# Layer 3 attention: order of TensorE's work in the 17 chunks that also prepare keys or values

## The chip, the cores and the metric

The kernel runs on the 8 cores of one Trainium2 chip. Each core works on two of the 16 batches, and no core sends anything to another. The metric is the device time of one execution in microseconds (us), that of the slowest core.

## The reference, cut to what matters

Four gated cross-attention layers, each with a feed-forward layer behind it, run over 56 tokens per batch, with 1500 context rows as keys and values. Layer 3 is the one that matters here. Its softmax runs over the 56 queries (axis 1), not over the keys, and it has two sets of keys and values made from the same context:

```python
K1p = K1 @ Wk1 + bk1
K2p = K2 @ Wk2 + bk2
V1p = K1p @ Wv1 + bv1
V2p = K2p @ Wv2 + bv2
K_ = jnp.concatenate([_split_heads(K1p), _split_heads(K2p)], axis=1)
V_ = jnp.concatenate([_split_heads(V1p), _split_heads(V2p)], axis=1)
scores = jnp.einsum('bqd,bkd->bqk', Q_, K_) / np.sqrt(DIM).astype(np.float32)
A = jax.nn.softmax(scores, axis=1)
out = Q_ + jnp.einsum('bqk,bkd->bqd', A, V_)
```

Keys are values' input: V is computed from the projected K.

## The kernel before, in words

`layer3_attention` handles a core's 2 batches x 2 sets = 4 sets of keys, each in 12 chunks of 125 keys: 48 chunks in all. Engines run their own instruction streams in program order and meet at semaphores. Every engine has one loop over m, and in its iteration m does several steps, each for a chunk that lies some iterations back (`TURN_LAG, SHIFT_LAG, FOLD_LAG, SUM_LAG, INV_LAG, SCALE_LAG, PV_LAG = 1, 1, 3, 4, 5, 6, 8`):

- TensorE (PE): `scores(m)` (L2558, 8 products into PSUM), a piece of the next set if iteration m has one, `turn(m - 1)` (L2582, two small products that transpose the negated maxima), `weigh(m - 8)` (L2605, the products of probabilities and values, the "products with values"; four column strips of 32), `subtract(m - 1)` (L2591, which takes the maxima off the scores in PSUM).
- VectorE (DVE): the maxima (L2660), their two bf16 parts (L2668, L2673; the second releases the turning), sums (L2679) and reciprocals (L2685) of earlier chunks, and the copy of a piece of values (L2417).
- ScalarE (ACT), in this order within an iteration: the copy of a piece of keys out of PSUM (`move_keys`, L2381), the copy of the turned maxima (`move_turned`, L2630), the exponential (`exp`, L2638), and up to two roundings of key pieces (`round_keys`, L2392).
- GpSimd (POOL): folding (L2723), scaling of values (L2733), rests of keys (L2399). SyncE queues the DMAs that lay rounded keys into rows (L2409).

The next set is prepared in three pieces of keys (one fp32 product each, L2363) and three of values (four fp32 products each, L2374), all through one PSUM bank. Two lists fix in which iterations:

```python
KEYS_AT = [[max(CHUNKS * (n - 1) - 1, 1) + 2 * i for i in range(C.PIECES)] for n in range(B * SETS3)]
VALUES_AT = [[CHUNKS * (n - 1) + 5 + 2 * i for i in range(C.PIECES)] for n in range(B * SETS3)]
```

So pieces of keys fall into iterations 1, 3, 5, 11, 13, 15, 23, 25, 27, and pieces of values into 5, 7, 9, 17, 19, 21, 29, 31, 33: 17 iterations, one of them (5) with both. Weighing starts at iteration 8, so iterations 1, 3, 5 and 7 have a piece and no weighing. `scores(12)`, the first of the second set, waits for the DMAs that lay that set's keys.

Of the kernel before, what the change touches and what calls it, by code (L numbers as in the profile page):

```python
# [2451 lines left out]
def layer3_attention(k, scope, C):  # L2452
# [9 lines left out]
    PER, TOTAL = SETS3 * CHUNKS, B * SETS3 * CHUNKS  # L2462
    RING, FOLD_RING, SLOTS_S, SLOTS_P = 9, 4, 2, 3

    TURN_LAG, SHIFT_LAG, FOLD_LAG, SUM_LAG, INV_LAG, SCALE_LAG, PV_LAG = 1, 1, 3, 4, 5, 6, 8
# [24 lines left out]
    with nc.Block() as block:  # L2490
        @block.tensor
        def _(pe):
            pe.wait_ge(C.pack_in, 16)
            pe.matmul(ps[:, 5, 0:TOK], w["Wq_rows"], k.xnT[:, 0:TOK], start=True, stop=True).then_inc(q_done, 1)
            pe.matmul(ps[:, 4, 0:TOK], w["Wq"], k.xnT[:, 0:TOK], start=True, stop=True).then_inc(q_done, 1)
            C.values(pe, 0, 1)
            pe.wait_ge(q_split, 1)
            tile = lambda t: ps[:, Q_BANK + t // (HT // 2), t % (HT // 2) * TOK:(t % (HT // 2) + 1) * TOK]
            pick_products(pe, k, [q[:, part, :] for part in range(PARTS)], tile).then_inc(q_picked, 1)
# [33 lines left out]
    KEYS_AT = [[max(CHUNKS * (n - 1) - 1, 1) + 2 * i for i in range(C.PIECES)] for n in range(B * SETS3)]  # L2533
    VALUES_AT = [[CHUNKS * (n - 1) + 5 + 2 * i for i in range(C.PIECES)] for n in range(B * SETS3)]

    def pieces_at(steps, m, lag=0):

        return [(n, steps[n].index(m - lag)) for n in range(1, B * SETS3) if m - lag in steps[n]]

    with nc.Block() as block:  # L2540
# [12 lines left out]
        @block.tensor  # L2553
        def _(pe):
            def products(m, t):

                b, n, c, at = m // PER, m // CHUNKS, chunk(m), t % (HT // 2)
                return pe.matmul(slot_banks(m)[:, t // (HT // 2), at * TP:(at + 1) * TP],  # L2558
                                 C.kx[:, n % SETS3, t, c * CH:c * CH + 128], qx[:, b, t, :],
                                 start=(at == 0), stop=True, skip_group_check=True)  # L2560

            def scores(m):

                if chunk(m) == 0:
                    pe.wait_ge(C.kx_in[m // CHUNKS], C.LAYS)
                if m == 0:
                    pe.wait_ge(qx_ready, 2)
                elif m == 1:

                    pe.wait_ge(qx_ready, 2 * B)  # L2570
                elif m >= SLOTS_P:

                    pe.wait_ge(exped, m - SLOTS_P + 1)
                for t in range(HT):
                    ins = products(m, t)
                ins.then_inc(s_done, 1)

            def turn(m):

                pe.wait_ge(low_ready, m + 1)  # L2580
                for a in range(2):
                    ins = pe.matmul(ps[0:2 * HEADS, slot(m) + a, TURN_AT:TURN_AT + TURN_COLS], minus[:, m % FOLD_RING, :],  # L2582
                                    ident16[0:CH, a * TURN_COLS:(a + 1) * TURN_COLS], start=False, stop=True,
                                    skip_group_check=True)
                ins.then_inc(top_turned, 1)

            def subtract(m):

                pe.wait_ge(top_moved, m + 1)
                for a in range(2):  # L2590
                    ins = pe.matmul(heads(slot_banks(m)[:, a, :]),  # L2591
                                    minus_T[:, m % SLOTS_S].rearrange("p a n -> p (a n)"),
                                    own_head[:, a * HEADS // 2:(a + 1) * HEADS // 2, :], start=False, stop=True,
                                    skip_group_check=True)
                ins.then_inc(sub_done, 1)

            def weigh(m):

                b, j = m // PER, m % PER
                if j == 0 and b > 0:  # L2600

                    pe.wait_ge(o_done, 2 * b - 1)
                pe.wait_ge(C.vs_ready, m + 1)
                for g in range(GROUPS):
                    ins = pe.matmul(ps[32 * g:32 * g + 32, O_BANK, 0:GQ], vs[:, m % RING, 32 * g:32 * g + 32],  # L2605
                                    pr[:, m % RING, g * GQ:(g + 1) * GQ], start=(j == 0), stop=(j == PER - 1))
                ins.then_inc(pv_done, 1)

            for m in range(TOTAL + PV_LAG):
                if m < TOTAL:  # L2610
                    scores(m)
                if m == 0:
                    C.values(pe, 0, 2)
                for n, piece in pieces_at(KEYS_AT, m):
                    C.keys(pe, n, piece)
                for n, piece in pieces_at(VALUES_AT, m):
                    C.values(pe, n, piece)
                if TURN_LAG <= m < TOTAL + TURN_LAG:
                    turn(m - TURN_LAG)
                if m >= PV_LAG:  # L2620
                    weigh(m - PV_LAG)
                if SHIFT_LAG <= m < TOTAL + SHIFT_LAG:
                    subtract(m - SHIFT_LAG)
# [270 lines left out]
```

## Time and profile before

| | |
|---|---|
| median of 3 runs | 588.38 us (586.61 to 589.93) |
| the profiled execution | 579.48 us |
| its span on the slowest core (core 3) | 577.7 us |
| spans of all cores | 569.6 to 577.7 us |
| busy on core 3 | PE 403.2, DVE 387.4, ACT 280.0, POOL 211.3 us |
| the loop over chunks on core 3 | from 432.22 us (first scores) |

The span runs from the first to the last instruction of one core; the time holds some 1.8 us more. The loop over chunks takes about a fifth of the span (it ends near 550 us), and each iteration takes 1.7 to 2.8 us. Times in the rows below are counted from the start of the span of core 3.

### The profile page before, as it was taken

The page shows a single profiled execution, that of the slowest core. Times are in us where ns is not written, and L with a number is a line of the kernel's source. Part 1 is how long each engine was busy: PE and PEld are TensorE (multiplying, and loading weights), DVE is VectorE, ACT ScalarE, POOL GpSimd, SP SyncE. Part 2 cuts the span into 40 slices and gives each one's busy share as a digit, 9 for nine tenths or more (in the row PEclk, how much of TensorE's full clock was granted, in tenths as well). Part 3 has the DMA queues.
Part 4 walks back from the last instruction along what each step waited for, and adds up shares of the span by engine and source line. Part 5 has one row for each costly group of instructions (what it writes and reads, how often), then busy time and mean ns, then how long its engine had stood idle before and what let it go on. Part 6 is the DMA issues. An engine that isn't in the chain of part 4 may idle for free. (4 is left out here: it accounts for less than half of the span.)

```text
span 577.7 us, 10171 instructions; the slowest of 8 cores (569.6 to 577.7 us)
## 1 busy us (share of the span) xinstructions
PE 403.2 (70%) x3785; PEld 267.6 (46%) x3785; DVE 387.4 (67%) x961; ACT 280.0 (48%) x470; POOL 211.3 (37%) x211
## 2 busy tenths in 40 slices
PE   4796979985415887975826589973646768787733
PEld 1553665663213564754823367851443435353311
DVE  2722683675665897774569968646436879899955
ACT  1744442422422876863432459655335565655521
POOL 9020360720000421400009901006805879787820
PEclk9878695675555898895955789995669999999976
DMA  8600038084001053074972000004260716060000
GB/s 225 160 1 2 1 78 163 6 176 136 1 1 54 2 136 79 1 152 152 272 193 61 0 3 23 2 1 167 49 154 1 185 30 161 1 161 2 3 0 4
DMA packets 13500, 43.32 MB, mean 75 GB/s; under 512 B 1806, under 2 KB 2046, under 8 KB 13452
## 3 DMA queue, kind: packets, MB, share of 16 engines
q1 hardware_dynamic: 13452, 42.68, 28.9%
q8 instruction: 30, 0.49, 0.4%
q14 instruction: 18, 0.15, 0.1%
HBM read 23.61 MB, written 0.06 MB: 41 GB/s over the span
## 5 line engine op out<-in xcount | busy, mean ns | idle before, releaser
L2660 DVE TENSOR_REDUCE ps<-ps 125x16 f32<-125x896 f32 x48 | 52.5, 1093 | 14.0 <-PE ps L2558 13.8
L2638 ACT ACTIVATE probs<-ps 125x896 f32<-125x896 f32 x48 | 44.0, 917 | 30.9 <-PE ps L2591 30.9
L2723 POOL TENSOR_TENSOR folded<-probs 125x448 f32<-125x448 f32 x48 | 54.4, 1135 | 2.6 <-ACT probs L2638 1.6
L2591 PE MATMUL ps<-own_head,minus_top_T 128*128 128x448 bf16 x96 | 26.5, 358 | 17.4 <-ACT minus_top_T L2630 17.4
L773 POOL TENSOR_TENSOR scores<-scores,inverse 128x448 f32<-128x448 f32 x16 | 16.3, 1018 | 57.4 <-DVE inverse L729 57.3
L1652 ACT ACTIVATE parts_region<-parts_region,xn_T 112x1500 f32<-112x1500 f32 x16 | 24.8, 1548 | 20.2 <-DVE xn_T L1732 20.1
L1726 DVE CUSTOM_DVE_ANT_0 l1a_logits<-ps,l1a_mask 112x1000 f32<-112x1000 f32 (+1 forms) x32 | 28.7, 934 | 8.0 <-PE ps L1550 7.8
L1550 PE MATMUL ps<-k_rows,l2a_q_blocks 128*112 128x500 bf16 x48 | 22.2, 462 | 16.3 <-DVE xn_T L1726 13.7
L1286 POOL TENSOR_SCALAR tok_tmp<-scratch 128x500 f32<-128x500 f32 x6 | 3.6, 602 | 79.3 <-ACT scratch L1185 79.3
L1652 ACT ACTIVATE l1a_logits<-l1a_logits,xn_T 112x1500 f32<-112x1500 f32 x16 | 24.8, 1550 | 15.2 <-DVE xn_T L1732 15.1
L2679 DVE TENSOR_REDUCE sums<-folded 125x16 f32<-125x448 f32 x48 | 29.1, 605 | 0.3 <-POOL folded L2723 0.3
L383 ACT ACT_TABLE_LOAD x17 | 21.8, 1283 | 15.2 <-PEq L1519 10.9
L2558 PE MATMUL ps<-q_blocks,k_rows 128*128 128x112 bf16 x384 | 26.7, 213 | 3.4 <-PEq L2490 1.8
L528 PE MATMUL ps<-ctx,l0a_pack 128*32 128x320 f32 x256 | 22.3, 511 | 9.6 <-DMA ctx<-in_ctx 8.2
L2558 PEld LDWEIGHTS ps<-q_blocks,k_rows 128*128 128x128 bf16 x384 | 23.4, 98 | 12.2 <-DMA k_rows<-k_parts 2.0
L1726 DVE CUSTOM_DVE_ANT_0 parts_region<-ps,l2a_fside,l2a_row_floor 112x1000 f32<-112x1000 f32 x16 | 20.1, 1259 | 12.9 <-PE ps L1552 12.6
L1667 ACT ACTIVATE l1a_probs_T<-ps 125x448 f32<-125x448 f32 x48 | 22.9, 542 | 11.9 <-PE ps L1565 11.8
L2605 PE MATMUL ps<-probs,v_scaled 125*32 125x224 f32 x384 | 27.6, 361 | 1.3 <-POOL v_scaled L2733 1.3
L665 ACT ACTIVATE scores<-scores 128x448 f32<-128x448 f32 x16 | 9.2, 576 | 38.8 <-DVE scores L719 38.8
L370 PE MATMUL ps<-const_pack,scratch 112*128 112x112 f32 x22 | 6.2, 398 | 29.5 <-DVE scratch L338 26.9
L1667 ACT ACTIVATE l2a_probs_T<-ps 125x448 f32<-125x448 f32 x48 | 22.9, 543 | 7.9 <-PE ps L1565 7.9
L1565 PEld LDWEIGHTS ps<-const_pack,parts_region 112*125 112x125 f32 x192 | 25.2, 202 | 2.8 <-issue 1.3
(400 smaller groups left out, 1115.2 us busy)
## 6 DMA issues: line engine op xcount, KB each, us to landing
k_rows<-parts_region SPq DMA_DIRECT2D x24, 375.0 KB, 7.1
k_rows<-k_parts SPq DMA_DIRECT2D x24, 375.0 KB, 5.9
l2a_fside<-in_fside SPq DMA_DIRECT2D x8, 656.2 KB, 20.3
parts_region<-in_ctxT SPq DMA_DIRECT2D x4, 750.0 KB, 6.4
experts<-in_experts SPq DMA_DIRECT2D x6, 384.0 KB, 5.2
ctx<-in_ctxT SPq DMA_DIRECT2D x2, 750.0 KB, 7.6
l1a_mask<-in_mask SPq DMA_DIRECT2D x2, 656.2 KB, 15.6
l2a_mask<-in_mask SPq DMA_DIRECT2D x2, 656.2 KB, 7.0
```

Source lines behind the costliest of these rows:

```text
L528: ins = pe.matmul(ps[STRIP_ROWS * j:STRIP_ROWS * (j + 1), fill_banks(n) + c, 0:cols], wt[:, at:at + STRIP_ROWS], src[:, j * cols:(j + 1) * ...
L1565: ins = pe.transpose(ps[0:CH, T_BANK + g, j * TP:(j + 1) * TP], lg[:, t % 4, c * CH:(c + 1) * CH], k.ident[0:TP, 0:TP])
L1652: act.activation(lg[:, t % 4, :], lg[:, t % 4, :], ACT.Exp, bias=neg[:, u, t:t + 1], accum_out=sums[:, u, t:t + 1]).then_inc(p_ready, 1)
L1667: act.activation(pT[:, t // 2 % 2, g * GT:(g + n) * GT, t % 2 * TP:(t % 2 + 1) * TP].rearrange("p (g j) n -> p g j n", g=n), ps[0:CH, T_BA ...
L1726: v.tensor_tensor_reduce(by_bank(lg[:, t % 4, part_keys(i)], i), score_banks(i), by_bank(add[:, part_keys(i)], i), 1.0, low[:, u:u + 1] if ...
L2558: return pe.matmul(slot_banks(m)[:, t // (HT // 2), at * TP:(at + 1) * TP], C.kx[:, n % SETS3, t, c * CH:c * CH + 128], qx[:, b, t, :], st ...
L2591: ins = pe.matmul(heads(slot_banks(m)[:, a, :]), minus_T[:, m % SLOTS_S].rearrange("p a n -> p (a n)"), own_head[:, a * HEADS // 2:(a + 1) ...
L2605: ins = pe.matmul(ps[32 * g:32 * g + 32, O_BANK, 0:GQ], vs[:, m % RING, 32 * g:32 * g + 32], pr[:, m % RING, g * GQ:(g + 1) * GQ], start=( ...
L2638: act.activation(pr[:, m % RING, :].rearrange("p (a n) -> p a n", a=2), slot_banks(m)[0:CH], ACT.Exp).then_inc(exped, 1)
L2660: v.tensor_reduce(top(m).rearrange("p (a h) -> p a h", a=2), slot_banks(m)[0:CH].rearrange("p a (h q) -> p a h q", q=S), X, ALU.max).then_ ...
L2679: v.tensor_reduce(sums[:, m % RING, :], folded[:, m % FOLD_RING, :].rearrange("p (h q) -> p h q", h=HEADS), X, ALU.add).then_inc(sum_done, 1)
L2723: pool.tensor_tensor(folded[:, m % FOLD_RING, :].rearrange("p (h q) -> p h q", h=HEADS), z[:, :, 0:S // 2], z[:, :, S // 2:S], ALU.add).th ...
```

## The change

In an iteration with a piece of the next set, TensorE's order becomes scores, weigh, turn, piece, subtract; before it was scores, piece, turn, weigh, subtract. Iterations without a piece keep theirs. No instruction is added, removed or resized, and no other engine's program changes.

```diff
                 if m == 0:
                     C.values(pe, 0, 2)
+                prepared = pieces_at(KEYS_AT, m) + pieces_at(VALUES_AT, m)
+                if prepared and m >= PV_LAG:
+                    weigh(m - PV_LAG)
+                if TURN_LAG <= m < TOTAL + TURN_LAG:
+                    turn(m - TURN_LAG)
                 for n, piece in pieces_at(KEYS_AT, m):
                     C.keys(pe, n, piece)
                 for n, piece in pieces_at(VALUES_AT, m):
                     C.values(pe, n, piece)
-                if TURN_LAG <= m < TOTAL + TURN_LAG:
-                    turn(m - TURN_LAG)
-                if m >= PV_LAG:
+                if not prepared and m >= PV_LAG:
                     weigh(m - PV_LAG)
                 if SHIFT_LAG <= m < TOTAL + SHIFT_LAG:
                     subtract(m - SHIFT_LAG)
```

TensorE's rows of iteration 11 (a piece of keys, L2363) and of the scores behind it, before:

```order
L2558 MATMUL ps<-q_blocks,k_rows 128x112 x8
L2363 MATMUL ps<-ctx,l3a_pack 128x500
L2582 MATMUL ps<-ident,minus_top 32x64 x2
L2605 MATMUL ps<-probs,v_scaled 32x224 x4
L2591 MATMUL ps<-own_head,minus_top_T 128x448 x2
```

The same iteration on TensorE now:

```order
L2558 MATMUL ps<-q_blocks,k_rows 128x112 x8
L2605 MATMUL ps<-probs,v_scaled 32x224 x4
L2582 MATMUL ps<-ident,minus_top 32x64 x2
L2363 MATMUL ps<-ctx,l3a_pack 128x500
L2591 MATMUL ps<-own_head,minus_top_T 128x448 x2
```

The piece of keys moved from right behind the scores to right ahead of the subtraction, behind the weighing and the turning. Iterations 13, 15, 23, 25 and 27 read alike, and iterations 9, 17, 19, 21, 29, 31 and 33 have L2374 (four products of values) in the place of L2363.

TensorE's rows of iteration 5, which has both pieces (L2363 and L2374) and no weighing yet, before:

```order
L2558 MATMUL ps<-q_blocks,k_rows 128x112 x8
L2363 MATMUL ps<-ctx,l3a_pack 128x500
L2374 MATMUL ps<-l3a_pack,k_T 125x128 x4
L2582 MATMUL ps<-ident,minus_top 32x64 x2
L2591 MATMUL ps<-own_head,minus_top_T 128x448 x2
```

And now:

```order
L2558 MATMUL ps<-q_blocks,k_rows 128x112 x8
L2582 MATMUL ps<-ident,minus_top 32x64 x2
L2363 MATMUL ps<-ctx,l3a_pack 128x500
L2374 MATMUL ps<-l3a_pack,k_T 125x128 x4
L2591 MATMUL ps<-own_head,minus_top_T 128x448 x2
```

The turning moved ahead of both pieces. ScalarE's rows of an iteration with a piece of keys are the same before and now: the copy of the piece, the copy of the turned maxima, the exponential, and the roundings.

```order
L2381 ACTIVATE k_T<-ps,l3a_pack 128x500
L2630 ACTIVATE minus_top_T<-ps 32x128
L2638 ACTIVATE probs<-ps 125x896
L2392 ACTIVATE k_parts<-k_T 128x500
L2392 ACTIVATE k_parts<-k_rest 128x500
```

Nothing moved here; the copy of the keys still stands ahead of the copy of the turned maxima.

## Rows read from the trace of the kernel before

**Rows 1.** The page: the span, and each engine's busy time, share and instructions.

```profile
span 577.7 us, 10171 instructions; the slowest of 8 cores (569.6 to 577.7 us)
PE 403.2 (70%) x3785; PEld 267.6 (46%) x3785; DVE 387.4 (67%) x961; ACT 280.0 (48%) x470; POOL 211.3 (37%) x211
```

**Rows 2.** Waits, 465 to 506 us: who waited for whom, total us, times, longest.

```profile
PE ps L2591 <- ACT minus_top_T L2630: 8.7, 13, 1.2
DVE ps L2660 <- PE ps L2558: 6.6, 8, 2.1
ACT k_T L2381 <- PE ps L2363: 1.9, 5, 0.4
```

**Rows 3.** Timeline, iterations 13 and 14: start us, us, engine, line, operation [idle before].

```profile
466.48 0.56 PE L2558 MATMUL ps<-q_blocks,k_rows 128*128 128x112 bf16 x8
466.88 1.06 PE L2363 MATMUL ps<-ctx,l3a_pack 128*128 128x500 f32 x2
467.87 0.20 PE L2582 MATMUL ps<-ident,minus_top 125*32 125x64 bf16 x1
467.98 0.68 ACT L2381 ACTIVATE k_T<-ps,l3a_pack 128x500 f32<-128x500 f32 x1 [0.38 <-PE ps L2363]
468.55 0.25 ACT L2630 ACTIVATE minus_top_T<-ps 32x128 bf16<-32x128 f32 x1
468.86 0.55 PE L2591 MATMUL ps<-own_head,minus_top_T 128*128 128x448 bf16 x2 [0.38 <-ACT minus_top_T L2630]
...
470.77 0.61 ACT L2392 ACTIVATE k_parts<-k_rest 128x500 bf16<-128x500 f32 x1
471.59 0.55 PE L2591 MATMUL ps<-own_head,minus_top_T 128*128 128x448 bf16 x2 [1.24 <-ACT minus_top_T L2630]
```

**Rows 4.** Timeline, iteration 17 (a piece of values) and 18.

```profile
478.06 1.10 DVE L2660 TENSOR_REDUCE ps<-ps 125x16 f32<-125x896 f32 x1 [0.68 <-PE ps L2558]
478.89 0.20 PE L2582 MATMUL ps<-ident,minus_top 125*32 125x64 bf16 x1
...
479.48 0.55 PE L2591 MATMUL ps<-own_head,minus_top_T 128*128 128x448 bf16 x2
479.87 0.56 PE L2558 MATMUL ps<-q_blocks,k_rows 128*128 128x112 bf16 x8
480.35 0.20 PE L2582 MATMUL ps<-ident,minus_top 125*32 125x64 bf16 x1
480.42 0.55 PE L2605 MATMUL ps<-probs,v_scaled 125*32 125x224 f32 x5
...
481.70 0.55 PE L2591 MATMUL ps<-own_head,minus_top_T 128*128 128x448 bf16 x2 [0.73 <-ACT minus_top_T L2630]
```

**Rows 5.** Timeline, iteration 23: its piece of keys, and the maxima of chunk 22.

```profile
490.69 1.06 PE L2363 MATMUL ps<-ctx,l3a_pack 128*128 128x500 f32 x2
...
491.17 0.17 DVE L2673 SCALAR_TENSOR_TENSOR minus_top<-ps,minus_top 125x16 bf16<-125x16 f32 x1
```

**Rows 6.** Timeline, iteration 1 (first two rows) and iteration 5 (last two).

```profile
434.62 0.17 DVE L2673 SCALAR_TENSOR_TENSOR minus_top<-ps,minus_top 125x16 bf16<-125x16 f32 x1
434.65 1.08 PE L2363 MATMUL ps<-ctx,l3a_pack 128*128 128x500 f32 x2 [0.55 <-DVE v L2417]
...
448.04 0.23 PE L2582 MATMUL ps<-ident,minus_top 125*32 125x64 bf16 x2
448.63 0.55 PE L2591 MATMUL ps<-own_head,minus_top_T 128*128 128x448 bf16 x2 [0.36 <-ACT minus_top_T L2630]
```

**Rows 7.** Timeline: the scores of chunk 12.

```profile
465.01 0.57 PE L2558 MATMUL ps<-q_blocks,k_rows 128*128 128x112 bf16 x8 [1.61 <-DMA k_rows<-k_parts]
```

**Rows 8.** Timeline: maxima in iteration 20, and the turning of iteration 33.

```profile
485.34 1.09 DVE L2660 TENSOR_REDUCE ps<-ps 125x16 f32<-125x896 f32 x1
...
517.76 0.20 PE L2582 MATMUL ps<-ident,minus_top 125*32 125x64 bf16 x1 [0.28 <-DVE minus_top L2673]
```

**Rows 9.** Windows: stretch, us, busy us (instructions) of each engine, PEclk, DMA.

```profile
490.00:506.00 16.00, 11.66 (x127) 5.51 (x128) 13.53 (x35) 10.97 (x20) 12.77 (x16) 1.00 0.00 2
```

## The prediction

> **What bounds the kernel now.** The page comes first [rows 1]: no engine is busy for more than 70% of the span, so waits decide, and they have to be read in the stretch that the change touches, the loop over chunks of layer 3. The view of waits over the middle of that loop [rows 2] says what TensorE waits for: the subtraction (L2591) stood idle 13 times for ScalarE's copy of the turned maxima (L2630), 8.7 us in all, and VectorE's maxima (L2660) stood idle 8 times for scores. So through much of this stretch a ring of TensorE and ScalarE sets the pace, and VectorE follows it.
>
> The timeline shows the ring in an iteration with a piece of keys [rows 3]. Scores start at 466.48, the piece of keys at 466.88, the turning at 467.87. ScalarE does not start the copy of the turned maxima then: its program has the copy of the keys (L2381) first, it starts that at 467.98, and L2630 follows at 468.55. The subtraction starts at 468.86, after 0.38 us in which TensorE was idle. From the start of the piece to the subtraction it is 468.86 - 466.88 = 1.98 us, and this whole stretch is piece, copy of keys, copy of maxima. The turning and the weighing stand beside it, not in it. That is the point on which everything below rests. In the iteration behind it, ScalarE has the exponential and two roundings ahead of the next L2630 (the second rounding starts at 470.77, the subtraction at 471.59 after 1.24 us idle), so that iteration starts from the subtraction and hands any delay on.
>
> **Pieces of keys with a weighing (iterations 11, 13, 15, 23, 25, 27).** The piece now starts behind the weighing and the turning, and ScalarE's two copies start after the piece, as before. The iteration grows by what those two take on TensorE ahead of the piece. The rows show the pair in the other order [rows 4]: scores at 479.87, turning at 480.35, so 0.48 from one to the other; the pair's modelled end is 481.70 - 0.73 = 480.97, 0.62 after the turning began. A piece after scores starts 0.40 behind them (466.88 - 466.48), although the scores' modelled end lies 0.56 behind their start, so the next matmul starts some 0.16 ahead of a modelled end. The piece would then start 0.48 + 0.62 - 0.16 = 0.94 after the scores in place of 0.40: **0.54 us later**. Lower bound: the four strips run side by side, and the last five records together last 0.55, so with perfect overlap about 0.55 - 0.16 = 0.39. Upper bound, with no overlap at the modelled end: 0.48 + 0.62 - 0.40 = 0.70. I take 0.54, which comes from the same instructions in the same loop.
>
> Whether the piece's weights load under the products ahead of it matters too. The trace shows that they can: the piece of keys in iteration 13 started 0.16 us ahead of the scores' modelled end, with its weights in place [rows 3], although both use all rows of the array; by this the price stays 0.54. "TensorE: Matmul & The Clock Gate" of the Trainium skill, in Part 3 on packing small matmuls, has it the other way: a weight load overlaps with running matmuls only where it goes to other rows of the array. By that rule the piece's loads would stand in the open behind the pair, and the sum would be that of the first rival below; this trace disagrees with it.
>
> Iteration 11 counts for nothing: behind it the scores of chunk 12 wait 1.61 us for the DMAs that lay the second set's keys [rows 7], and 0.54 fits into that. Iteration 23 is different, as the turning meets a wait there. The maxima of chunk 22 are ready at 491.17 + 0.17 = 491.34, and the piece of keys had started at 490.69 [rows 5]. VectorE was not waiting for scores in this part of the loop (its maxima have no idle time ahead of them [rows 8]), so both move by the same earlier delay. The turning starts some 0.06 after the maxima are ready (the like wait is in [rows 8]), and about 0.1 later the piece: 491.50 - 490.69 = **0.81 us**; bounds 0.75 and 0.97. Iterations 13, 15, 25 and 27 cost 0.54 each, **2.16 us** together (1.56 to 2.80). What is queued behind the moved piece is its copy on ScalarE, the copy of the maxima, the exponential and the roundings, and VectorE's maxima of the next chunk but one, which already waited for TensorE 0.68 us at 478.06 [rows 4]. Nothing there has slack to swallow the delay.
>
> **Pieces of values with a weighing (9, 17, 19, 21, 29, 31, 33).** No ScalarE copy stands behind a piece of values ahead of L2630. Before, turning to subtraction took 479.48 - 478.89 = 0.59; now the pair stands ahead at 0.54 and the turned maxima are copied under the piece. That is 0.05 us less on TensorE, and most of these iterations are paced by VectorE anyway (no idle ahead of its maxima at 485.34 [rows 8]). In iteration 33 the turning waits for the maxima until 517.76 [rows 8] and the piece now queues behind it, but VectorE, which paces there, needs that piece only in the next iteration. I count zero.
>
> **The start (1, 3, 5, 7).** No weighing yet. In iteration 1 the turning waits for maxima ready at 434.79, and the piece of keys, which had started at 434.65, comes about 0.3 later [rows 6]. Iteration 3 costs the turning alone, about 0.1. In iteration 5 the values follow the keys anyway, and the 0.59 between turning and subtraction (448.04 to 448.63) goes, less 0.1 for the turning ahead: -0.5 [rows 6]. Together **-0.1** (-0.3 to +0.1). The roundings of iteration 6 start the chain of DMAs that chunk 12 waits for, so this -0.1 passes on, while what iterations 7, 9 and 11 gain or lose vanishes in the 1.61 us.
>
> **The sum.** -0.1 + 2.16 + 0.81 = +2.87 us, with bounds -0.3 + 1.56 + 0.75 = 2.0 and 0.1 + 2.80 + 0.97 = 3.9. From iteration 28 on VectorE starts from scores that came 2.87 later and keeps that to the end. The profiled execution of 579.48 (span 577.7) would become 582.3. The median of the runs, 588.38, lies 8.9 above it; the delay is time of waits, which adds to either: 588.38 + 2.87 = **591.2**. The granted clock is 1.00 in this stretch [rows 9], the higher level, and 0.5 us more idle per iteration with keys leaves TensorE busy for most of it, so I take it to stay.
>
> **The rivals.**
> - *More than the sum.* The loads of the piece's weights stand open behind the pair, and the turning waits also in iterations 13 or 25. A load of the piece ends before its first product; were some 0.2 us (about the difference between 0.62 and 0.40) exposed in each of five iterations, it adds 1.0: 592.2 or more. Against it: the overlap in [rows 3]. Chance 0.10.
> - *Absorbed.* VectorE or GpSimd turns out to set the pace from 465 to 506 us and the later piece is hidden, as in 19 and 21. GpSimd is busy 12.77 of 16 us and VectorE 13.53 [rows 9], which is high; but VectorE's waits are for scores [rows 2]. 588.4, chance 0.13.
> - *Faster.* TensorE's idle 0.38 ahead of the subtraction [rows 3] is what the change fills: the turned maxima would be copied while the piece runs, and the subtraction would follow it at once. Six iterations with keys at 0.38 give -2.3, hence 586.1. This decides only if L2630 can run before L2381, that is, if ScalarE reaches the turned maxima ahead of the keys; its program has them the other way round and the program isn't changed. Chance 0.06.
> - *As summed,* 0.71.
>
> **How the numbers follow.** About 0.5% (2.9 us) is what a measurement of this kernel can tell from no change, and the sum lies almost on that line. Of the 0.71 as summed I give 0.36 to slower and 0.35 to the same. Slower: 0.36 + 0.10 = 0.46. Same: 0.35 + 0.13 = 0.48. Faster: 0.06. The bounds 2.0 and 3.9 give 590.4 to 592.3; to take in part of the two neighbouring rivals and the spread of the runs (586.61 to 589.93, so a median moves by about 1) the range is 589.0 to 593.2.
>
> **What would show it.** In the changed kernel's timeline, iterations 13, 15, 25 and 27 should take 3.3 us from subtraction to subtraction in place of 2.77, with TensorE idle about 0.9 ahead of the subtraction in place of 0.38 and the piece 0.94 behind the scores. Iteration 23 should show the turning waiting for L2673. ScalarE's L2381 should wait for its piece about 0.9 in place of 0.38. The scores of chunk 12 should start within 0.3 us of before, and iterations from 34 on should be unchanged at their pace. The wrong case shows first in the gap between scores and piece: were it 0.5, the delay isn't there; were the subtraction to follow the piece at once, ScalarE's order is not what I read.

## The result and the profile after

The changed kernel took a median of 591.49 us in 21 runs (586.23 to 601.46); the kernel before, run beside it, 585.57 us in 21 (578.62 to 605.56). The ratio is 1.012, interval 1.009 to 1.015: slower by some 7 us. (In some executions of either kernel the cores of a die run some per cent slower at a lower clock; the ratio leaves those out, so it is not quite the 5.9 us between the two medians.) I had forecast 591.2, a slowdown of 2.87 us with bounds 2.0 to 3.9. The time landed in my range by luck: the kernel before, run more often, turned out 2.8 us faster than the median I started from. From that start the measured slowdown of 5.9 us would have given 594.3, above my 593.2. The size of the slowdown was forecast at less than half, and I had put slightly more on "the same" (0.48) than on "slower" (0.46).

The page of the changed kernel, its slowest core (2), shows the first sign of what I missed: TensorE busy for 421.2 us with the same 3785 instructions that took 403.2 on the slowest core before [rows 1].

```profile
span 591.6 us, 10171 instructions; the slowest of 8 cores (579.7 to 591.6 us)
PE 421.2 (71%) x3785; PEld 279.8 (47%) x3785; DVE 389.3 (66%) x961; ACT 280.9 (47%) x470; POOL 211.5 (36%) x211
```

The same matmuls take longer where the granted clock is lower. But first the step that I had forecast. This is the timeline of core 3 in iteration 15, a piece of keys at full clock (after the change, L2660, L2630 and L2638 read L2663, L2633 and L2641):

```profile
477.40 0.56 PE L2558 MATMUL ps<-q_blocks,k_rows 128*128 128x112 bf16 x8
477.89 0.58 PE L2605 MATMUL ps<-probs,v_scaled 125*32 125x224 f32 x8
478.29 0.22 PE L2582 MATMUL ps<-ident,minus_top 125*32 125x64 bf16 x2
478.44 1.11 PE L2363 MATMUL ps<-ctx,l3a_pack 128*128 128x500 f32 x2
479.58 0.68 ACT L2381 ACTIVATE k_T<-ps,l3a_pack 128x500 f32<-128x500 f32 x1 [1.06 <-PE ps L2363]
480.16 0.25 ACT L2633 ACTIVATE minus_top_T<-ps 32x128 bf16<-32x128 f32 x1
480.46 0.55 PE L2591 MATMUL ps<-own_head,minus_top_T 128*128 128x448 bf16 x2 [0.92 <-ACT minus_top_T L2633]
```

Scores to weighing 0.49, weighing to turning 0.40, turning to piece 0.15: the piece starts 1.04 behind the scores, where it had been 0.40 [rows 3]. Behind it everything is as it was, ScalarE's two copies and then the subtraction, 2.02 after the piece (1.98 before). TensorE's wait ahead of the subtraction grew from 0.38 to 0.92. Iterations 13, 15, 25 and 27 took 3.45 to 3.46 us at full clock, in place of 2.77: 0.69 more, where I had 0.54.

Waits on core 3 over the middle of the loop (470 to 511 us), beside [rows 2]:

```profile
PE ps L2591 <- ACT minus_top_T L2633: 9.3, 11, 1.2
DVE ps L2663 <- PE ps L2558: 9.1, 9, 2.4
ACT k_T L2381 <- PE ps L2363: 5.6, 5, 1.3
```

ScalarE's wait for pieces of keys went from 1.9 to 5.6 us in 5 waits: the 0.7 per iteration, seen from ScalarE.

Then the clock. The loop from the first scores to the last exponential took 116.5 to 119.6 us on the eight cores before, mean 117.1. In the changed kernel it took 121.1 to 127.4, mean 123.8, so +6.8 us: that accounts for the measured slowdown. The three cores at full clock up to iteration 30 stand at 121.1 to 121.5. The windows of core 4 (first row) and core 3 (second row), the same stretch of the loop, 6 to 12 us behind the first scores on the first and the first 18 us on the second:

```profile
429.40:435.40 6.00, 4.57 (x22) 2.01 (x19) 2.90 (x6) 2.97 (x6) 3.31 (x3) 0.50 0.01 1
```

```profile
436.50:454.50 18.00, 11.72 (x100) 7.24 (x100) 11.19 (x24) 9.67 (x18) 8.08 (x8) 1.00 0.01 2
```

The column ahead of the last two is the granted clock. On core 4 it fell to the lower of its two levels (0.50, that is 1.2 GHz), and the subtraction and the scores take 0.93 and 0.95 there where they take 0.55 and 0.56 at full clock:

```profile
438.69 0.93 PE L2591 MATMUL ps<-own_head,minus_top_T 128*128 128x448 bf16 x2 [1.21 <-ACT minus_top_T L2633]
439.40 0.95 PE L2558 MATMUL ps<-q_blocks,k_rows 128*128 128x112 bf16 x8
```

The same thing happens in iteration 33, on core 3 this time. Its turning waits for VectorE's maxima, as it did before. Then the piece of values stood in front of it, and TensorE was idle for 0.79 us ahead of the piece and for 0.28 us behind it [rows 8]:

```profile
516.34 1.14 PE L2374 MATMUL ps<-l3a_pack,k_T 128*125 128x128 f32 x8 [0.79 <-DVE v L2417]
```

Now the piece is queued behind the turning:

```profile
526.15 0.23 PE L2582 MATMUL ps<-ident,minus_top 125*32 125x64 bf16 x2 [1.70 <-DVE minus_top L2676]
526.32 2.07 PE L2374 MATMUL ps<-l3a_pack,k_T 128*125 128x128 f32 x8
...
528.18 0.95 PE L2591 MATMUL ps<-own_head,minus_top_T 128*128 128x448 bf16 x2
528.93 0.94 PE L2558 MATMUL ps<-q_blocks,k_rows 128*128 128x112 bf16 x8
...
529.90 1.10 DVE L2663 TENSOR_REDUCE ps<-ps 125x16 f32<-125x896 f32 x1 [0.73 <-PE ps L2558]
```

TensorE sat idle for 1.70 us, the products of values then took 2.07 in place of 1.14, and VectorE, which had paced this stretch, waited 0.73 us. That cost 0.8 us here. Six of the eight cores showed a clock of 0.84 around that iteration (from the exponential of chunk 30 to that of 34) and lost 0.2 to 0.8. On the other two (0 and 5) TensorE was idle for the same 1.70 us, the clock stayed at 1.00 and nothing was lost: the wait alone doesn't decide whether the clock falls.

So two theories. **Theory A**: the new order costs fixed waits of about 4 us, and the lower clock is chance that the kernel before would show too. **Theory B**: the longer idle stretches that the new order makes bring the clock down. Later a **theory C** had to be told from B: something in the new order itself, not its idle time, does it.

### The profile page after: what moved, and what is told of

Its sections match the earlier page's. It is cut to its first block and busy times, and to the rows that moved or that the text cites. A ratio compares the mean times of both kernels' runs of the same rounds, so it can differ in the third digit from the quotient of the medians.

```text
span 591.6 us, 10171 instructions; the slowest of 8 cores (579.7 to 591.6 us)
## 1 busy us (share of the span) xinstructions
PE 421.2 (71%) x3785; PEld 279.8 (47%) x3785; DVE 389.3 (66%) x961; ACT 280.9 (47%) x470; POOL 211.5 (36%) x211
## 5 line engine op out<-in xcount | busy, mean ns | idle before, releaser
L2663 DVE TENSOR_REDUCE ps<-ps 125x16 f32<-125x896 f32 x48 | 52.5, 1094 | 22.2 <-PE ps L2558 21.9
L2641 ACT ACTIVATE probs<-ps 125x896 f32<-125x896 f32 x48 | 44.0, 917 | 40.5 <-PE ps L2591 40.5
L2591 PE MATMUL ps<-own_head,minus_top_T 128*128 128x448 bf16 x96 | 28.8, 384 | 20.5 <-ACT minus_top_T L2633 20.4
L2558 PEld LDWEIGHTS ps<-q_blocks,k_rows 128*128 128x128 bf16 x384 | 25.9, 105 | 12.4 <-issue 4.9
L2558 PE MATMUL ps<-q_blocks,k_rows 128*128 128x112 bf16 x384 | 29.4, 225 | 1.9 <-PEq L2490 1.9
L2399 POOL TENSOR_TENSOR k_rest<-k_T,k_parts 128x500 f32<-128x500 f32 x12 | 13.6, 1134 | 43.0 <-ACT k_parts L2392 43.0
L1565 PEld LDWEIGHTS ps<-const_pack,parts_region 112*125 112x125 f32 x192 | 27.1, 214 | 2.9 <-issue 1.5
## 6 DMA issues: line engine op xcount, KB each, us to landing
l1a_mask<-in_mask SPq DMA_DIRECT2D x2, 656.2 KB, 16.5
```

Of the source, the lines that this page charges most:

```text
L1565: ins = pe.transpose(ps[0:CH, T_BANK + g, j * TP:(j + 1) * TP], lg[:, t % 4, c * CH:(c + 1) * CH], k.ident[0:TP, 0:TP])
L2591: ins = pe.matmul(heads(slot_banks(m)[:, a, :]), minus_T[:, m % SLOTS_S].rearrange("p a n -> p (a n)"), own_head[:, a * HEADS // 2:(a + 1) ...
L2641: act.activation(pr[:, m % RING, :].rearrange("p (a n) -> p a n", a=2), slot_banks(m)[0:CH], ACT.Exp).then_inc(exped, 1)
L2663: v.tensor_reduce(top(m).rearrange("p (a h) -> p a h", a=2), slot_banks(m)[0:CH].rearrange("p a (h q) -> p a h q", q=S), X, ALU.max).then_ ...
```

## The experiments

Where the tables speak of "low early", they count cores whose granted clock was below 1.00 in the stretch from 6 to 18 us behind the first scores (roughly iterations 3 to 7). "Loop" is from the first scores to the last exponential, mean over the eight cores. "Keys" is the length of iterations 13, 15, 25 and 27 at full clock, from one exponential to the next, as are all lengths of iterations below. The ratio is to the kernel before, with its interval.

| kernel | keys, us | low early | loop, us | ratio |
|---|---|---|---|---|
| before, first profile | 2.77 | 0 of 8 | 117.1 | |
| before_again | 2.77 | 0 of 8 | 116.9 | |
| changed, first profile | 3.45 | 4 of 8 | 123.8 | 1.012 (1.009 to 1.015) |
| after_again | 3.45 | 5 of 8 | 125.3 | 1.013 (1.007 to 1.020) |
| keys_only | 3.45 | 4 of 8 | 123.3 | 1.008 (1.003 to 1.013) |
| values_only | 2.77 | 2 of 8 | 119.0 | 1.001 (0.996 to 1.005) |
| keep_busy | 3.45 | 1 of 8 | 122.6 | 1.008 (1.004 to 1.011) |
| turn_first | 3.06 | 6 of 8 | 121.8 | 1.013 (1.007 to 1.019) |
| copy_twice | 3.32 | 8 of 8 | 127.8 | 1.018 (1.013 to 1.023) |
| after_act | 2.56 | 0 of 8 | 116.9 | 0.993 (0.989 to 0.997) |
| after_act_2 | 2.56 | 0 of 8 | 117.1 | 0.999 (0.996 to 1.002) |
| before_act | 2.37 | 5 of 8 | 116.2 | 0.998 (0.994 to 1.002) |
| before_act_2 | 2.37 | 6 of 8 | 116.1 | 0.998 (0.994 to 1.001) |
| act_and_busy | 2.37 | 0 of 8 | 114.5 | 0.990 (0.986 to 0.994) |

**before_again and after_again: is it chance?** No edit.

> The kernel before, unchanged, for a second profile. Theory A (the new order costs fixed waits, and the lower clock seen at the start of the loop on five cores of the changed kernel is a matter of chance): some cores of this profile show a granted clock under 0.9 in the first 26 us of the chunk loop too. Theory B (the longer idle stretches of the new order bring the clock down): all eight cores stay at 1.00 from the first scores on and the loop takes 116.5 to 119.7 us on each, as in the first profile of before.

> The changed kernel, unchanged, for a second profile and an interval. Both theories: iterations 13, 15, 25 and 27 take 3.45 us on cores at full clock, 0.69 over before. Theory A: loop +4 to +4.5 us on every core at full clock, the other cores scattered as before's would be; ratio 1.007. Theory B: again three or more of eight cores fall to half clock somewhere in the first 26 us of the loop and the loop's mean over the cores is 6 us or more over before; ratio 1.010 to 1.014.

Sixteen cores of before, none low early; sixteen of the changed kernel, nine. (Two cores of before show 0.97 further on; one of them lost 1.1 us in iteration 13, behind the wait for the keys' DMAs.) Theory A doesn't fit that. The second profile's loop was 8.4 us over before, on the one core at full clock only 4.1. Core 1 of it shows how far it can go, at 1.2 GHz for most of the first 26 us (windows of 6, 6, 6 and 8 us):

```profile
429.10:435.10 6.00, 5.64 (x28) 3.82 (x28) 3.40 (x7) 1.02 (x2) 0.00 (x0) 0.50 0.01 1
435.10:441.10 6.00, 4.38 (x26) 2.75 (x26) 2.14 (x4) 3.32 (x6) 2.53 (x3) 0.50 0.01 1
441.10:447.10 6.00, 3.46 (x21) 1.40 (x20) 2.73 (x7) 3.08 (x7) 2.54 (x3) 0.78 0.00 0
447.10:455.10 8.00, 6.51 (x30) 3.89 (x28) 3.60 (x7) 3.23 (x6) 3.15 (x5) 0.50 0.01 2
```

The column behind the length of the stretch is TensorE's busy time: the same work takes longer there, so it is high (5.64 of 6) where the clock is low, and does not mean that more was done.

**keys_only and values_only: which half of the change costs?** The new order only in iterations with keys, or only in iterations with values alone (the second has `[] if pieces_at(KEYS_AT, m) else pieces_at(VALUES_AT, m)` in the added line):

```diff
-                prepared = pieces_at(KEYS_AT, m) + pieces_at(VALUES_AT, m)
+                prepared = pieces_at(KEYS_AT, m)
...
-                if TURN_LAG <= m < TOTAL + TURN_LAG:
+                if prepared and TURN_LAG <= m < TOTAL + TURN_LAG:
                     turn(m - TURN_LAG)
...
+                if not prepared and TURN_LAG <= m < TOTAL + TURN_LAG:
+                    turn(m - TURN_LAG)
```

> New order only in iterations with a piece of keys (1, 3, 5, 11, 13, 15, 23, 25, 27); the pieces of values alone in theirs keep the old order. Both theories: iterations 13, 15, 25, 27 at 3.45 us and iteration 23 at 3.7. Theory A: loop +4 us at full clock. Theory B: the clock falls early in the loop on some cores as in the changed kernel, but the stretch around iteration 33 stays at 1.00 since the old order fills the wait there with the piece of values. Ratio 1.007 under A, 1.009 to 1.013 under B.

> New order only in iterations with a piece of values and none of keys (7, 9, 17, 19, 21, 29, 31, 33). Both theories: iterations with keys back at 2.77 us. Theory A: loop equal to before within 0.3 us, ratio 1.000. Theory B: full clock early on, 0.84 around iteration 33 on most cores, costing 0.2 to 0.8 us there; ratio 1.000 to 1.002.

Keys alone bring the 3.45 us and the early dips (four of eight cores), and a clock of 1.00 around iteration 33 on all eight cores. Values alone leave the keys at 2.77 and bring 0.84 around iteration 33 on three cores, not on most as I expected (16.5 to 16.7 us from chunk 30 to 37 in place of 15.8). Two of its cores were low early, which I had not expected of either theory. But those dips lie in iterations that the edit doesn't touch: up to iteration 6 this kernel has the program of before, and both cores were already low in the first 6 us. So chance has a part after all, and the fair count is by what stands in iterations 1 to 5: with the old order 2 of 24 cores low early, with the new one (changed kernel, keys_only, turn_first below) 19 of 32. Counting only cores whose clock was 1.00 over the first 6 us, hardly touched by the change, it is none of 21 with the old order and 15 of 26 with the new. Theory A is wrong in that the order matters, and right in that it decides nothing for a single core. The fixed price is all with the keys; with the values goes the dip around iteration 33. (The ratio of keys_only, 1.008 with an interval of 1.003 to 1.013, fits both theories; the clocks tell them apart.)

**keep_busy: fill the waits with work.** The changed kernel, with products on TensorE that nobody reads:

```diff
+            def fill(m, times):
+                for i in range(times):
+                    pe.matmul(ps[:, O_BANK, 256:480].rearrange("p (h q) -> p h q", q=S), ident16[:], own_head[:, 0:4, :],
+                              start=(m == 1 and i == 0), stop=True, skip_group_check=True)
...
+                if m == CHUNKS:
+                    fill(m, 6)
                 if m < TOTAL:
                     scores(m)
...
+                if m in (1, 2, 3, 4, 6, 8, 11):
+                    fill(m, 4)
                 if SHIFT_LAG <= m < TOTAL + SHIFT_LAG:
                     subtract(m - SHIFT_LAG)
```

> The changed kernel with extra products on TensorE, whose result nobody reads: four of 224 columns ahead of the subtraction in iterations 1, 2, 3, 4, 6, 8 and 11, and six ahead of the scores of chunk 12, where TensorE would wait anyway. Waits and order stay as in the changed kernel. Theory B (the longer idle brings the clock down): early clock dips become rare, the loop's mean over the cores falls from 124 to 125 to about 121 us, and the ratio to before from 1.013 to about 1.008. Theory A (dips are chance, or come of something other than idle time of TensorE): as many dips, mean at 124 or more.

Low early went from nine of sixteen to one of eight, and that one carried it over from its first iteration. Chunks 0 to 10 took 26.4 to 27.5 us on all cores (up to 32.4 without the filling). Core 5, for instance, the first 18 us:

```profile
435.00:441.00 6.00, 4.71 (x46) 3.37 (x47) 3.50 (x8) 2.41 (x5) 0.00 (x0) 1.00 0.00 1
441.00:447.00 6.00, 4.54 (x38) 2.58 (x36) 3.62 (x7) 4.04 (x8) 3.32 (x3) 1.00 0.00 1
447.00:453.00 6.00, 4.41 (x37) 2.94 (x38) 4.07 (x11) 3.22 (x7) 4.77 (x5) 1.00 0.01 3
```

The waits that were not filled kept their dips: 0.84 around iteration 33 on six cores, and an iteration with keys at 4.7 to 4.8 us on three. The mean was 122.6, not the 121 I expected, for that reason. With more work on TensorE the loop became shorter, by 1.2 and 2.7 us against the two profiles of the changed kernel, and the early dips were rare. That speaks for B. The whole kernel isn't shown to be faster: the intervals around 1.008, 1.012 and 1.013 overlap.

**copy_twice: the wait without the order.** The kernel before with its old order, but ScalarE copies each piece of keys a second time, into a tile that nobody reads:

```diff
         act.activation(kT[:, n % SETS3, columns(piece)], ps[:, BANK, 0:KP], ACT.Identity,
+                       bias=w[f"bk{n % SETS3 + 1}"][:, 0:1])
+        act.activation(spare[:, PIECES * n + piece, :], ps[:, BANK, 0:KP], ACT.Identity,
                        bias=w[f"bk{n % SETS3 + 1}"][:, 0:1]).then_inc(C.k_moved, 1)
```

> The kernel before, with its old order, and a second copy of each piece of keys by ScalarE (into a tile nobody reads) ahead of the copy of the turned maxima: about 0.6 us more wait of TensorE ahead of the subtraction in the nine iterations with keys, as the changed kernel has, but with no change on TensorE. Theory B (longer idle of TensorE brings the clock down): early dips on three or more of the eight cores, iterations 13, 15, 25, 27 at about 3.35 us on cores at full clock, loop's mean 4.5 us or more over before. Theory C (the dips belong to the new order of TensorE's instructions, not to its idle time): no dips, loop about 3 us over before on every core.

The test of B against C, and all eight cores were low early. Four of them had started the loop low, ahead of the first second copy; the other four were at 1.00 and all fell. TensorE's program is the one of before; its wait ahead of the subtraction is as in the changed kernel in iteration 15 and longer in iterations 1 and 3 (1.32 and 1.30 us on core 5, where before has 0.76 and the changed kernel 0.92). Timeline of core 5 (lines moved by up to 3; L2384 is the second copy), and its windows:

```profile
479.81 0.68 ACT L2382 ACTIVATE k_T<-ps,l3a_pack 128x500 f32<-128x500 f32 x1 [0.38 <-PE ps L2364]
480.38 0.67 ACT L2384 ACTIVATE spare<-ps,l3a_pack 128x500 bf16<-128x500 f32 x1
480.94 0.25 ACT L2633 ACTIVATE minus_top_T<-ps 32x128 bf16<-32x128 f32 x1
481.25 0.55 PE L2594 MATMUL ps<-own_head,minus_top_T 128*128 128x448 bf16 x2 [0.93 <-ACT minus_top_T L2633]
```

```profile
436.10:442.10 6.00, 3.76 (x16) 1.61 (x15) 2.90 (x6) 3.37 (x7) 3.31 (x3) 0.72 0.01 1
442.10:448.10 6.00, 4.21 (x24) 2.20 (x24) 3.33 (x8) 3.12 (x6) 3.73 (x4) 0.68 0.00 0
448.10:456.10 8.00, 5.09 (x25) 3.31 (x25) 3.25 (x8) 3.60 (x7) 2.22 (x4) 0.50 0.02 5
```

The ratio of 1.018 shows the price beside runs of before. The loop was 10.8 us over before, of which 0.55 in each of the five later iterations with keys is fixed, 2.8 us together. Theory C is out: the clock falls with the old order too, once TensorE has to wait longer. (In iteration 5 the second copy also holds the piece of values back, so this kernel waits a little longer there than the changed one.)

**turn_first: the weighing's share of the delay.** Only the turning stays ahead of the piece:

```diff
-                prepared = pieces_at(KEYS_AT, m) + pieces_at(VALUES_AT, m)
-                if prepared and m >= PV_LAG:
-                    weigh(m - PV_LAG)
...
-                if not prepared and m >= PV_LAG:
+                if m >= PV_LAG:
                     weigh(m - PV_LAG)
```

> Order scores, turn, piece, weigh, subtract; ScalarE as before. Only the turning stands ahead of the piece, so iterations 13, 15, 25, 27 cost the turning alone: about 2.95 to 3.05 us in place of 3.45 (weighing and turning) and 2.77. Iteration 23 still waits for the maxima, about 3.6. Loop +1.5 to +2 us at full clock; dips fewer than in the changed kernel under theory B, since the idle ahead of the subtraction is smaller. Ratio 1.003 to 1.007.

3.06 us (3.27 in iteration 13): 0.29 for the turning ahead of the piece, and the 0.39 up to 3.45 for the weighing. The wait ahead of the subtraction was back at 0.40 (core 7, iteration 15):

```profile
474.21 0.55 PE L2591 MATMUL ps<-own_head,minus_top_T 128*128 128x448 bf16 x2 [0.40 <-ACT minus_top_T L2630]
```

Iteration 23 came to 3.20, under the 3.6 I expected. Six cores were low early all the same, against my expectation of fewer: in iterations 1 to 5 there is no weighing, so there this kernel has the same instructions in the same order as the changed one, and I had overlooked that. The one core at full clock took 118.6 us, 1.8 over before. The ratio, 1.013, is above the 1.003 to 1.007 that I expected, in only four runs.

**after_act and before_act: is ScalarE's order the reason?** ScalarE copies the turned maxima ahead of the keys, once with TensorE's new order and once with the old (where iteration 5 must keep its order, as the values wait for the keys' copy):

```diff
-                for n, piece in pieces_at(KEYS_AT, m):
-                    C.move_keys(act, n, piece)
                 if TURN_LAG <= m < TOTAL + TURN_LAG:
                     move_turned(m - TURN_LAG)
+                for n, piece in pieces_at(KEYS_AT, m):
+                    C.move_keys(act, n, piece)
```

> The changed kernel with ScalarE's copy of the turned maxima moved ahead of its copy of the keys in iterations with keys. If the step from piece to copy of keys to copy of maxima is what makes iterations with keys long, the subtraction follows the piece at once: iterations 13, 15, 25, 27 at about 2.45 us in place of 3.45, iteration 23 at about 2.7, TensorE idle near 0 ahead of the subtraction. Loop 115 to 116 us at full clock, few dips, ratio 0.995 to 0.999. If another wait stands behind it, they stay above 3 us.

> The kernel before with the same move on ScalarE (iteration 5, where values wait for the keys' copy, keeps the old order). The turning still stands behind the piece, the weighing covers the copy: iterations 13, 15, 23, 25, 27 at about 2.4 us in place of 2.77, like those with values. Loop about 115 us, full clock, ratio 0.995 to 0.998. If ScalarE's order were of no account, 2.77 as before.

Yes. With the swap the new order has iterations with keys at 2.56 us in place of 3.45, and the subtraction follows the piece with no idle time. That was my "faster" rival: its condition, which the change lacked, supplied by hand. The old order with the swap gets 2.37, the better of the two.

But neither gave what the iterations promise. after_act gained early (chunks 0 to 10 in 24.6 to 26.2 us, before 26.2 and more) and gave it back at chunk 12, where the keys' DMAs set the start: chunks 10 to 12 took 6.9 to 9.3 us in place of about 6, and the clock dipped behind that wait, so that iteration 13 took up to 4.2 us. before_act was low early on 11 of 16 cores over its two profiles, although its iterations are shorter; on the others the loop took 114.1 to 114.8 us. This pair also limits theory B. The longest early waits of all are after_act's, in iterations 2 and 4, and no core of it fell in that stretch; before_act waits less than the kernel before, 0.36 in place of 0.76 in iterations 1 and 3, and fell. The rows are of after_act's core 0 (iteration 4) and before_act's core 3 (iteration 3, ahead of its fall):

```profile
439.91 0.55 PE L2591 MATMUL ps<-own_head,minus_top_T 128*128 128x448 bf16 x2 [1.80 <-ACT minus_top_T L2633]
```

```profile
439.27 0.55 PE L2591 MATMUL ps<-own_head,minus_top_T 128*128 128x448 bf16 x2 [0.36 <-ACT minus_top_T L2630]
```

So neither the longest wait nor the sum of the waits says by itself where the clock falls.

**after_act_2 and before_act_2: again.**

> The changed kernel with ScalarE's copies swapped, again, as its loop (mean 116.9 us, before 117.0) does not account for a ratio of 0.993. If the loop is all that differs the ratio is 0.997 to 1.001 and the mean 116 to 117.5 us; if the version is faster in a lasting way, the ratio is again under 0.996.

> The kernel before with ScalarE's copies swapped, again, beside the one above: iterations with keys at 2.37 us, loop's mean 115 to 117 us, ratio 0.994 to 0.999.

after_act_2 gave 0.999 (0.996 to 1.002), so the 0.993 of the first time does not last; the loop's 117 us had said so. before_act_2 repeated 0.998. Neither is shown to be faster than before.

**act_and_busy: the swap and the filling.** before_act with `fill(m, 8)` in iterations 2, 4 and 6, `fill(m, 4)` in 8, both ahead of the subtraction, and `fill(m, 10)` ahead of the scores of chunk 12.

> The kernel before with ScalarE's copies swapped in iterations with keys (but not in 5), and with extra products nobody reads in the waits of TensorE in iterations 2, 4, 6, 8 and ahead of the scores of chunk 12. Under theory B the early dips that the swap alone showed go: loop near 114.5 us on most cores, mean 2 us or more below before, ratio 0.993 to 0.997. Else the mean stays at 116.2, as with the swap alone.

No core low early behind its first 6 us, no dip at chunk 12, 113.9 to 115.3 us on every core, and 579.95 us at a ratio of 0.990 (0.986 to 0.994): measured faster than before, and by more than the 0.993 to 0.997 that I expected. The loop accounts for 2.6 of those 6 us. Where the rest comes from isn't shown, in six runs that were not repeated, and after_act's 0.993, which its loop did not account for either, did not come again. Windows of core 3:

```profile
433.20:439.20 6.00, 5.09 (x48) 3.52 (x48) 4.29 (x8) 3.20 (x7) 0.00 (x0) 1.00 0.01 3
439.20:445.20 6.00, 4.66 (x43) 2.87 (x43) 3.87 (x10) 4.09 (x10) 4.63 (x5) 1.00 0.00 0
445.20:451.20 6.00, 4.46 (x38) 2.83 (x35) 4.08 (x10) 3.59 (x6) 3.78 (x5) 1.00 0.01 3
```

## Why the prediction was right or wrong

- **What bounds an iteration with keys: right.** Piece, copy of keys, copy of maxima, subtraction; after_act, which takes the copy of keys out of that chain, removes the delay and more.
- **Iterations 13, 15, 25, 27: right kind, too small.** 0.69 measured for the term of 0.54, at the upper bound of 0.70. I had let the piece start 0.16 ahead of the pair's modelled end, as behind scores, and had priced the pair from rows in which the weighing came last. Now the turning is last: scores to weighing 0.49, weighing to turning 0.40, turning to piece 0.15, so the piece starts 1.04 behind the scores and not 0.94, 0.07 ahead of the modelled end (478.29 + 0.22 = 478.51). Another 0.04 lies between piece and subtraction, 2.02 for 1.98. Together 2.76 us for my 2.16.
- **Iteration 23: right, slightly low.** 3.69 - 2.77 = 0.92 for 0.81, within its bounds.
- **The start: wrong sign, small.** On core 3 iteration 1 cost 0.39 and iteration 3 0.30, where I had 0.3 and 0.1, and iteration 5 gave 0.39, where I had 0.5: +0.3 for my -0.1. That is above my bound of +0.1. The gains of iteration 7 (0.4) and the loss of iteration 11 vanished at chunk 12, as forecast.
- **Iterations 17 to 21 and 29, 31: right.** Nothing gained, nothing lost.
- **Iteration 33: wrong.** I counted zero since VectorE paces there. I saw that the piece would queue behind the waiting turning, but not that it had covered part of TensorE's wait. With 1.70 us idle in one stretch the clock came down on six of eight cores, and VectorE had to wait.
- **"The granted clock is 1.00 in this stretch, so I take it to stay": wrong, and the larger part of the miss.** Fixed waits come to 4.1 and 4.3 us (120.9 and 121.1 us on the one core of each profile that was at full clock throughout, median of before 116.8), already past my upper bound of 3.9. The loop's mean is 6.8 and 8.4 us over before in the two profiles, so the clock adds 2.5 to 4.3 us, for which the sum had nothing. The row I read the clock from [rows 9] is of 490 to 506 us, where it did stay. The early iterations have no weighing, and TensorE is less busy there, 7.37 of 12 us where [rows 9] has 11.66 of 16: I never read the clock's risk in that stretch. Core 3 of the kernel before, 6 to 18 us behind its first scores:

```profile
438.22:450.22 12.00, 7.37 (x60) 4.32 (x60) 7.58 (x17) 7.28 (x14) 8.08 (x8) 1.00 0.01 2
```

- **The weight loads: left open.** Here are the loads of the piece's weights on core 3, before (iteration 13) and after (iteration 15):

```profile
466.83 0.30 PEld L2363 LDWEIGHTS ps<-ctx,l3a_pack 128*128 128x128 f32 x2
```

```profile
478.44 0.30 PEld L2363 LDWEIGHTS ps<-ctx,l3a_pack 128*128 128x128 f32 x2
```

  Before, the load started 0.05 ahead of the piece's first product (466.88). Behind the turning it starts together with it (478.44), 0.15 behind the turning's start, though still ahead of the turning's modelled end. So part of the missing 0.15 per iteration may be a load that no longer hides; no run separates it. The rule of the Trainium skill, "TensorE: Matmul & The Clock Gate", Part 3 (a load overlaps with running matmuls only where it goes to other rows of the array) disagrees with the trace before and isn't settled by the one after.
- **The rivals.** "Absorbed" did not happen. "More than the sum" came out in its size. What it named can hold at most 0.15 us in each of four iterations, 0.6 in all; the rest is the clock and the start. "Faster" was excluded for the right reason.
- **The page on the clock.** The Trainium skill's page "TensorE: Matmul & The Clock Gate", Part 1 on HAM oscillation, describes a kernel whose clock falls back at each wait for a DMA between bursts of matmuls. In kind the runs agree: longer waits, and the clock down to 1.2 GHz early on nine of sixteen cores, before on none. In size they don't: the waits described there are longer than any here, where the longest in the changed kernel's early iterations was 1.62 us at full clock. It was a reason to look at the clock, not a forecast of this loss.

## What to carry to other kernels

When a piece of work is moved behind another, follow what waits for the piece on the engine that reads it: here a copy in program order ahead of the urgent one made the filler the critical part. A wait that is paid by TensorE can cost twice, once as time and once by the clock: read the granted clock in the sparsest stretch that the change touches, not in the middle. And products that nobody reads can pay: on top of ScalarE's new order they took the loop's mean from 116.1 to 114.5 us. The whole kernel's ratio went from 0.998 to 0.990, more than the loop explains, and that was measured once.

## What the runs showed of the hardware that I had not expected

- A clock that was 1.00 early on all sixteen cores of before had little margin. Iterations 1 and 3 longer by 0.39 and 0.30 us put 19 of 32 cores low early, and 0.57 us more on ScalarE in each of iterations 1, 3 and 5 (copy_twice) all eight, four of which had started low.
- It is not a matter of how long the iterations are: before_act has the shorter ones and was low early on 11 of 16 cores. Nor is it the length of single waits: after_act, with the longest (1.80 us), was low early on none of sixteen, though its clock dipped behind the wait at chunk 12. Why the one and not the other stays open; the runs here don't tell which stretch of waiting decides, and cores with the same program differ within one execution.
- At the low clock, scores and subtraction take 0.94 in place of 0.56 us; ScalarE's part of such an iteration keeps its pace, so iterations 13 to 27 with keys that a dip hit took 3.6 to 5.6 us in place of 3.45, not twice as long.
